# Two directions per matmul and split, copies in scan order, and a buffer per half of F in the second layer's front

**Trace summary.** How to read it: one execution, slowest core, us unless ns; L and a number is a source line. 1 busy time by engine, 2 the same in 40 slices (tenths; PEclk the granted TensorE clock), 3 DMA queues, 4 the chain that set the end, 5 groups by cost and what they waited for, 6 DMA issues and landing times. The chain is left out here.

```text
span 15226.1 us, 151544 instructions
## 1 busy us (share of the span) xinstructions
PE 11083.8 (73%) x35656; PEld 5563.8 (37%) x35656; DVE 12227.0 (80%) x11212; ACT 6946.3 (46%) x8851; POOL 10830.2 (71%) x5782
## 2 busy tenths in 40 slices
PE   6647777777777777766577777777777777769766
PEld 3322222222222222244233333333333333547555
DVE  2349999999999999744599999999999999442455
ACT  6544444444444444434444444444444444413244
POOL 0019999999999999400499999999999999103300
PEclk6769999999999999767799998999999999857865
DMA  3347777778777787542366666666666666354511
GB/s 103 112 104 191 191 197 191 197 190 197 191 191 196 192 197 191 157 118 74 108 187 187 188 186 188 186 186 187 188 187 187 187 187 187 116 136 139 125 52 47
DMA packets 1052461, 2483.01 MB, mean 163 GB/s; under 512 B 290545, under 2 KB 389114, under 8 KB 1033794
## 3 DMA queue, kind: packets, MB, share of 16 engines
q1 hardware_dynamic: 1051585, 2473.45, 60.0%
HBM read 2234.19 MB, written 238.73 MB: 162 GB/s over the span
## 5 line engine op out<-in xcount | busy, mean ns | idle before, releaser
L791 POOL TENSOR_TENSOR l1s_p<-l1s_h,l1s_c 128x704 f32<-128x704 f32 x2304 | 3827.5, 1694 | 125.2 <-PE l1s_psY L630 95.8
L791 POOL TENSOR_TENSOR l0s_p<-l0s_h,l0s_c 128x1024 f32<-128x1024 f32 x1536 | 3579.3, 2350 | 68.5 <-PE l0s_psY L630 62.7
L630 PE MATMUL l1s_psY<-l1s_p,l1s_ident 128*128 128x512 f32 (+1 forms) x9216 | 3442.5, 508 | 99.1 <-DVE l1s_yacc L855 90.4
L630 PE MATMUL l0s_psY<-l0s_p,l0s_ident 128*128 128x512 f32 x6144 | 3197.9, 655 | 120.6 <-DVE l0s_yacc L855 108.6
L722 ACT ACTIVATE l1s_a<-l1s_dt,l1s_A 128x704 f32<-128x704 f32 x2304 | 1954.8, 849 | 2536.4 <-DVE l1s_h L844 2530.5
L722 ACT ACTIVATE l0s_a<-l0s_dt,l0s_A 128x1024 f32<-128x1024 f32 x1536 | 1713.2, 1116 | 2531.5 <-DVE l0s_h L844 2518.6
L630 PEld LDWEIGHTS l1s_psY<-l1s_p,l1s_ident 128*128 128x128 f32 x9216 | 1740.5, 208 | 1666.6 <-issue 1385.1
L844 DVE TENSOR_TENSOR_SCAN l0s_h<-l0s_a,l0s_h,l0s_b 128x1024 f32<-128x1024 f32 x936 | 2170.5, 2338 | 0.0
L844 DVE TENSOR_TENSOR_SCAN l1s_h<-l1s_a,l1s_h,l1s_b 128x704 f32<-128x704 f32 x1248 | 2061.2, 1670 | 0.0
L630 PEld LDWEIGHTS l0s_psY<-l0s_p,l0s_ident 128*128 128x128 f32 x6144 | 1262.1, 209 | 1548.8 <-issue 1257.1
L620 PE MATMUL l1s_psB<-l1s_Bt,l1s_selB 96*128 96x512 bf16 (+1 forms) x3744 | 912.0, 326 | 1187.7 <-DVE l1s_b L829 1095.3
(11 more groups left out here) (312 smaller groups left out, 15756.4 us busy)
## 6 DMA issues: line engine op xcount, KB each, us to landing
l1s_c<-bc SPq DMA_DIRECT2D x2304, 352.0 KB, 3.7
l0s_c<-bc SPq DMA_DIRECT2D x3072, 256.0 KB, 4.3
l1s_brow<-bc SPq DMA_DIRECT2D x432, 352.0 KB, 5.0
l0s_brow<-bc SPq DMA_DIRECT2D x576, 256.0 KB, 5.2
signs<-l0a_sg SPq DMA_DIRECT2D x32, 768.0 KB, 9.7
l0b_S<-signs SPq DMA_DIRECT2D x16, 1536.0 KB, 11.5
a<-l2b_A SPq DMA_DIRECT2D x16, 1536.0 KB, 5.1
l2c_A<-a SPq DMA_DIRECT2D x32, 768.0 KB, 9.1
```

Of the source, the lines that this page charges most:

```text
L630: mm = nc.tensor.matmul(psY[:, x:y], ident[:], p[:, n % PB, x:y], start=(n == 0), stop=(n == N - 1))
L791: nc.gpsimd.tensor_tensor(p[:, n % PB, :], h[:, n, :], c_[:, i % CB, :], ALU.mult).then_inc(p_made, 1)
```

**Timings so far.**

| what | before |
|---|---|
| median of three runs | 15229.78 us |
| the profiled execution's own time | 15228.22 us |
| its span | 15226.1 us |
| mean granted TensorE clock | 0.858 |
| busy over the span: PE, DVE, ACT, POOL | 73%, 80%, 46%, 71% |
| span of the changed stage in the trace | about 6672 to 7438 us |
| busy in that stage: PE, DVE, ACT, POOL | 461.45, 327.99, 300.51, 0.00 us |

**Computes.**

```python
xf = jnp.fft.rfft2(x, axes=(1, 2), norm='ortho')            # 64 x 33 frequencies
x1 = jnp.stack([xf.real, xf.imag], axis=4).reshape(B, H, Wf, 2 * C)
xz = x1 @ in_proj_w.T                                        # 192 -> 768
xc, z = jnp.split(xz, 2, axis=-1)
xc = depthwise 3x3 convolution of xc (384 channels)
xc = jax.nn.silu(xc + conv_b)
x_hw = xc.reshape(B, D, L); x_wh = xc.transpose(0, 1, 3, 2).reshape(B, D, L)
x_hwwh = jnp.stack([x_hw, x_wh], axis=1)
xs = jnp.concatenate([x_hwwh, jnp.flip(x_hwwh, -1)], 1)      # 4 directions
x_dbl = jnp.einsum('bkdl,kcd->bkcl', xs, x_proj_w)           # 384 -> 44 rows per direction
dts, Bs, Cs = jnp.split(x_dbl, [R, R + N], axis=2)           # 12, 16, 16 rows
```

**Modification.** F gets one buffer per half, with a semaphore each, and its loads are issued a whole image ahead. The rows phase takes directions 0 and 1, then 2 and 3, in one matmul each: 108 output rows, the second direction at partition 64, with 20 zero columns of weights between them. Six chunks are now 11 or 10 image rows of 33. Each chunk leaves PSUM in two copies, one per direction, that write the value buffer in scan order. The three casts and two subtractions work on all 108 partitions of a pair. Stores go out per pair. GpSimd clears both value buffers once.

```diff
-    M = 44
+    M, GAP, MP = 44, 64, 108
     ZB = 4
+    ROWS = (0, 11, 22, 33, 44, 54, 64)
+    RC = len(ROWS) - 1
...
-        F = t.sb("F", [128, 32, 96])
+        F = [t.sb(f"F{i}", [128, 32, 96]) for i in range(2)]
...
-        wx = t.sb("wx", [128, 3, 4, M])
+        wx = t.sb("wx", [128, 3, 2, MP])
...
-        val, rest = [t.sb(f"val{i}", [M, LF]) ...], [t.sb(f"rest{i}", [M, LF]) ...]
-        parts = [t.sb(f"parts{i}", [32, 3, LF], BF16) for i in range(2)]
+        val, rest = [t.sb(f"val{i}", [MP, LF]) ...], [t.sb(f"rest{i}", [MP, LF]) ...]
+        parts = [t.sb(f"parts{i}", [MP, 3, LF], BF16) for i in range(2)]
...
+        def in_image_order(v, k):
+            v = v.rearrange("p (w h) -> p h w", h=HF) if k % 2 else v.rearrange("p (h w) -> p h w", w=WF)
             return v[:, ::-1, ::-1] if k >= 2 else v
...  load(b, half)
-                    sp.wait_ge(cols_mm, START + b * 16 + half * 8)
+                    sp.wait_ge(cols_mm, START + b * 16 - 16 + half * 8 + 8)
                     for ri in (1, 0):
-                        sp.dma_start(F[ri * 64:ri * 64 + 64],
+                        sp.dma_start(F[half][ri * 64:ri * 64 + 64],
...
                 load(0, 0)
                 load(0, 1)
+                load(1, 0)
+                load(1, 1)
                 store_z(0)
-                load(1, 0)
                 with sp.Fori(0, 2) as b:
                     store_u(b)
-                    load(b + 1, 1)
+                    load(b + 2, 0)
+                    load(b + 2, 1)
                     store_z(b + 1)
-                    load(b + 2, 0)
                     store_rows(b)
                 store_u(2)
-                load(3, 1)
                 store_z(3)
...  rows on TensorE
-                    for k in range(4):
+                    for k in range(2):
                         for c in range(RC):
...
                             for m in range(3):
-                                mm = nc.tensor.matmul(psM[c % 2][0:M, 0:RW], wx[:, m, k, :], u[:, m, c * RW:(c + 1) * RW],
+                                mm = nc.tensor.matmul(psM[c % 2][0:MP, 0:(ROWS[c + 1] - ROWS[c]) * WF], wx[:, m, k, :], u[:, m, x],
                                                       start=m == 0, stop=m == 2)
...  rows on ScalarE
-                    for k in range(5):
-                        it, q = b * 4 + k, k % 2
-                        if k < 4:
+                    for k in range(3):
+                        it, q = b * 2 + k, k % 2
+                        if k < 2:
...
-                                nc.scalar.activation((rest if k else val)[q][:, c * RW:(c + 1) * RW],
-                                                     psM[c % 2][0:M, 0:RW], ACT.Copy).then_inc(val_made, 1)
+                                for j in range(2):
+                                    o = j * GAP
+                                    ins = nc.scalar.activation(
+                                        in_image_order(val[q][o:o + M, :], 2 * k + j)[:, ROWS[c]:ROWS[c + 1], :],
+                                        psM[c % 2][o:o + M, 0:(ROWS[c + 1] - ROWS[c]) * WF].rearrange("p (h w) -> p h w", w=WF), ACT.Copy)
+                                ins.then_inc(val_made, 1)
                         if k:
                             act.wait_ge(rest_made, START + it)
-                            nc.scalar.activation(parts[1 - q][:, 1, :], rest[1 - q][0:32, :], ACT.Copy).then_inc(mid_made, 1)
-                        if k < 4:
+                            nc.scalar.activation(parts[1 - q][:, 1, :], rest[1 - q][:], ACT.Copy).then_inc(mid_made, 1)
+                        if k < 2:
                             act.wait_ge(val_made, START + it * RC + RC)
-                            if k:
-                                nc.scalar.activation(rows_of(val[q][:], k), order(rest[q][:], k), ACT.Copy).then_inc(in_order, 1)
-                                act.wait_ge(in_order, START + b * 3 + k)
-                            nc.scalar.activation(parts[q][:, 0, :], val[q][0:32, :], ACT.Copy).then_inc(hi_made, 1)
+                            nc.scalar.activation(parts[q][:, 0, :], val[q][:], ACT.Copy).then_inc(hi_made, 1)
...  split on VectorE, twice per image instead of four times
-                    nc.vector.tensor_tensor(rest[q][0:32, :], val[q][0:32, :], parts[q][:, 0, :], ALU.subtract).then_inc(rest_made, 1)
+                    nc.vector.tensor_tensor(rest[q][:], val[q][:], parts[q][:, 0, :], ALU.subtract).then_inc(rest_made, 1)
...
+            @block.gpsimd
+            def _(pool):
+                for i in range(2):
+                    nc.gpsimd.memset(val[i][:], 0.0).then_inc(val_cleared, 1)
```

More of the change, by code:

```diff
@@ L1386, in gated_branch @@
         zt = t.sb("zt", [128, ZB, CP])
-        val, rest = [t.sb(f"val{i}", [M, LF]) for i in range(2)], [t.sb(f"rest{i}", [M, LF]) for i in range(2)]
-        parts = [t.sb(f"parts{i}", [32, 3, LF], BF16) for i in range(2)]
+        val, rest = [t.sb(f"val{i}", [MP, LF]) for i in range(2)], [t.sb(f"rest{i}", [MP, LF]) for i in range(2)]
+        parts = [t.sb(f"parts{i}", [MP, 3, LF], BF16) for i in range(2)]
         psF = [t.ps(f"psF{i}", (96, 4, 2, WF)) for i in range(2)]
@@ L1392, in gated_branch @@
         sem = t.sem
-        weights_loaded, f_loaded, cols_mm, x1_made, proj_mm, pad_made, z_made = map(
-            sem, ("weights_loaded", "f_loaded", "cols_mm", "x1_made", "proj_mm", "pad_made", "z_made"))
-        tap_done, u_made, u_stored, rows_mm, val_made, hi_made, rest_made, mid_made, rest2_made, lo_made, cleared, in_order = map(
+        weights_loaded, cols_mm, x1_made, proj_mm, pad_made, z_made = map(
+            sem, ("weights_loaded", "cols_mm", "x1_made", "proj_mm", "pad_made", "z_made"))
+        tap_done, u_made, u_stored, rows_mm, val_made, hi_made, rest_made, mid_made, rest2_made, lo_made, cleared, val_cleared = map(
             sem, ("tap_done", "u_made", "u_stored", "rows_mm", "val_made", "hi_made", "rest_made", "mid_made", "rest2_made",
-                  "lo_made", "cleared", "in_order"))
+                  "lo_made", "cleared", "val_cleared"))
+        f_loaded = [sem("f_loaded0"), sem("f_loaded1")]
         z_stored, stored = [sem(f"z_stored{i}") for i in range(ZB)], [sem(f"stored{i}") for i in range(2)]
[L1399 to L1405, removed]
+        def in_image_order(v, k):
+            v = v.rearrange("p (w h) -> p h w", h=HF) if k % 2 else v.rearrange("p (h w) -> p h w", w=WF)
             return v[:, ::-1, ::-1] if k >= 2 else v
-        def rows_of(v, k):
-            return v.rearrange("p (a b) -> p a b", b=HF if k % 2 else WF)
         t.start()
@@ L1418, in load @@
                 def load(b, half):
-                    sp.wait_ge(cols_mm, START + b * 16 + half * 8)
+                    sp.wait_ge(cols_mm, START + b * 16 - 16 + half * 8 + 8)
                     for ri in (1, 0):
-                        sp.dma_start(F[ri * 64:ri * 64 + 64],
+                        sp.dma_start(F[half][ri * 64:ri * 64 + 64],
                                      f_in[b, ri * 64 + half * 32:ri * 64 + half * 32 + 32, :].rearrange(
-                                         "k (w c) -> w k c", c=96)).then_inc(f_loaded, 16)
+                                         "k (w c) -> w k c", c=96)).then_inc(f_loaded[half], 16)
                 def store_z(b):
@@ L1438, in store_rows @@
                 def store_rows(b):
-                    for k in range(4):
[L1440 to L1444, removed]
+                    for j in range(2):
+                        sp.wait_ge(lo_made, START + b * 2 + j + 1)
+                        for k in (2 * j, 2 * j + 1):
+                            o = k % 2 * GAP
+                            sp.dma_start(r_out[b, k], val[j][o + 32:o + 44, :]).then_inc(stored[j], 16)
+                            sp.dma_start(bc_out[b, k], val[j][o:o + 32, :]).then_inc(stored[j], 16)
+                            for i in range(3):
+                                sp.dma_start(b_out[b, k, 32 * i:32 * i + 32, :], parts[j][o:o + 32, i, :]).then_inc(stored[j], 16)
                 load(0, 0)
                 load(0, 1)
+                load(1, 0)
+                load(1, 1)
                 store_z(0)
-                load(1, 0)
                 with sp.Fori(0, 2) as b:
                     store_u(b)
-                    load(b + 1, 1)
+                    load(b + 2, 0)
+                    load(b + 2, 1)
                     store_z(b + 1)
-                    load(b + 2, 0)
                     store_rows(b)
                 store_u(2)
-                load(3, 1)
                 store_z(3)
@@ L1465, in _ @@
                 for s in stored:
-                    sp.wait_ge(s, START + 8 * 80)
+                    sp.wait_ge(s, START + 4 * 160)
             @block.tensor
@@ L1475, in project @@
                         if g % 8 == 0:
-                            pe.wait_ge(f_loaded, START + b * 64 + g // 8 * 32 + 32)
```

(34 more changed lines are left out.)

**Forecast.** One ScalarE queue running through every step was taken to bound the changed stage. Savings of 192 (three iterations), 52 (last rows phase) and 11 (first projection) made 255 us: predicted 14,975 us, range 14,935 to 15,010.

**After the run.** Change in run time: -1.6%.

| | before | after |
|---|---|---|
| median | 15224.14 us (4 runs) | 14979.97 us (4 runs, 14978.93 to 14985.90) |
| the profiled execution's own time | 15228.22 us | 14979.12 us |
| its span | 15226.1 us | 14977.2 us |
| first F copy to the table load of the next stage | 740.94 us | 491.56 us |
| granted TensorE clock over the span | 0.858 | 0.860 |

The ratio is 0.9842, with a 95% interval of 0.9825 to 0.9859: 244 us less. The stage alone, from ScalarE's first copy of transformed columns to the table load that opens the scan, is 249.4 us shorter. Upstream the stage begins 5 us later than before, and the rest of the program after it is 4.9 us shorter (7783.57 against 7788.45 us), so the rest of the program is as long as it was within 0.1%.

What follows compares the result with a forecast made beforehand.

Steps and rivals of the forecast that it cites:

- The chain: Rows phase after the convolution frees ScalarE: four casts of 1.96 and two subtractions of 2.35 remain, about 12.7 us.
- Partitions are free: Rows phase, paired directions: casts priced at 1.96 us and subtractions at 2.35; TensorE's cost for chunks unchanged.
- The iteration: Three loop iterations: each loses 53 us of rows phase and 11 us waiting for F's second half, 64; together 192.
- The first projection: First projection, before the loop iterations: gains its own 11 us from the removed wait for F's second half.
- The chunks: Rows phase: twelve paired chunks cost TensorE the same and end at the same 7256.2; copies stay below TensorE's 1.78 us.
- The last rows phase: Last rows phase, no convolution beside it: chain ends 55 us sooner, ten last stores instead of five give back about 3.
- The buffer per half of F: ScalarE's copy at 7178.24: the 11.01 us wait for F's second half goes, and VectorE's convolution comes forward as much.
- The slower end: Whole stage transfer-bound: about 54 MB at 65 GB/s takes 840 us instead of 766, kernel 15,303 us; slower 0.01.
- The clock: TensorE's granted clock, 0.76 in the iteration, may move either way as waits shrink; some 30 us allowed.

**Why the prediction was right, and which of its terms missed.**

The prediction said that one ScalarE chain sets the length of the second layer's front, that halving the rows phase and removing the wait for F's second half would shorten it, and that the kernel would take 14,975 us. It took 14979.97 us, 244 less than the 15224.14 us of the kernel before. The main cause is the pairing: with directions in pairs alone, the separate ordering passes and the single F buffer kept, the kernel took 15060.74 us, 166 less, and its stage 173.0 us less. Adding the ordered copies (each chunk goes from PSUM straight into scan order) shortened the stage by 28.6 us more, and adding the buffer per half of F by another 47.8: 249.4 in all, the stage's whole gain. The mechanism held; three terms of the sum were mis-sized, by 0.5 to 2.3 us each in the last rows phase, and they are named below.

**The chain.** The claim was that after the convolution frees ScalarE only four casts and two subtractions are left, about 12.7 us (4 x 1.96 + 2 x 2.35 make 12.5). The trace of the third loop iteration has 13.1 us (7119.76 to 7132.81), where the kernel before had 65.6. The list was not quite the right one. Five casts and three subtractions run, and the chain goes through three of each: cast, subtraction, the second pair's first subtraction, cast, subtraction, cast, 12.9 us. The cast of the second pair's first bf16 part, which the prediction counted, runs beside VectorE, and one subtraction more is on the chain. That the two lists differ by only 0.4 us is luck, as a cast and a subtraction cost nearly the same. Most of those 65.6 us went to the third and fourth direction, whose chunk copies began at 7279.76 and 7303.18, 23.4 us apart. One such direction was made of 5.9 us of waiting for the stores of the direction two back, 10 us of chunk copies behind TensorE, and 8 to 10 us of casts and ordering. With a set of row buffers for each direction and nothing else changed, the store wait went and an iteration took 10.1 us less; the other 34 of the 44 us that pairs alone take off an iteration are left, by subtraction, to the casts, subtractions and chunks that a second direction no longer needs. No run takes these 34 us apart.

**Partitions are free.** The prediction priced casts and subtractions over 108 partitions as those over 32. The subtraction took 2352 ns instead of 2346, a cast 1.96 us in both. The chunks of the kernel with pairs alone came 1.83 us apart for 363 columns and 108 output rows, those of the kernel before 1.77 us for 352 columns and 44 rows: the same per column. The Trainium skill, page "VectorE: DVE Perf Modes", section "The TRN2 errata", gives an fp32 `tensor_tensor` add as (N+151)/0.96 ns. With the 2112 elements per partition as N that makes an estimate of 2357 ns for these subtractions, and the trace agrees at 32 and at 108 partitions.

**The iteration, said to lose 64 us.** Between the same points the three loop iterations lost 64.8, 63.0 and 63.7 us: 191.5 against a predicted 192. In the third, 11.1 us of the 63.7 are the convolution, which ended 98.2 us into the iteration instead of 109.3 as the loads came forward, and 52.6 are the rows phase behind it; 11 and 53 were predicted. ScalarE's wait for the convolution is still there, 6.2 us instead of 8.0. The first projection, said to gain 11 us, gained 10.8. With the 47.0 of the last rows phase these make the stage's 249.4 us, where the prediction had 255.

**The chunks were said to end where they ended before.** They ended later: from the last z tile to the last copy the twelve chunks took 23.3 us instead of 21.5. A pair's two copies take 1.29 us per chunk, below TensorE's 1.8 as the prediction said, but behind the 1.96 us cast between the pairs ScalarE has to catch up, and TensorE stood 0.92 us for it. In the loop the wait for the convolution hides this; in the last image nothing does.

**The last rows phase, said to lose 52 us after its stores.** It lost 47.0 (107.85 to 60.82), so 5 us were missing. The chunks ended 2.0 us later in the phase than before. The chain behind them took 13.2 us where the prediction had 12.6, some 0.5 more. The stores were the largest miss, 2.3 us: from the last cast's end to the next stage took 14.8 us instead of 9.5, 5.3 more where 3 were allowed. SyncE's queue shows it still issuing at 7187.7, 8.9 us after the last cast, where before it was done in 3.5; from there the next stage took 5.9 us to begin in both kernels (kernel after first, then the kernel before):

```profile
7177.06 2.52 SPq L1442 DMA_DIRECT2D b<-l1b_parts  x3
7179.62 0.69 SPq L1439 DMA_DIRECT2D r<-l1b_val  x1
7180.36 0.57 SPq L1440 DMA_DIRECT2D bc<-l1b_val  x1
7180.98 2.80 SPq L1442 DMA_DIRECT2D b<-l1b_parts  x3
7183.81 0.65 SPq L1439 DMA_DIRECT2D r<-l1b_val  x1
7184.84 0.32 SPq L1440 DMA_DIRECT2D bc<-l1b_val  x1
7185.21 2.53 SPq L1442 DMA_DIRECT2D b<-l1b_parts  x3
```

```profile
7428.19 0.31 SPq L1441 DMA_DIRECT2D r<-l1b_val  x1
7428.55 0.34 SPq L1442 DMA_DIRECT2D bc<-l1b_val  x1
7428.94 2.76 SPq L1444 DMA_DIRECT2D b<-l1b_parts  x3
```

The prediction had allowed 3 us for five more stores. The ten stores took 8.1 us to issue (7179.62 to 7187.74) where five had taken 3.5, which is 4.6 more; the other 0.7 us is that the first pair's last stores were still being issued when the last cast ended at 7178.86.

**The buffer per half of F, said to be worth 11 us per image.** With F back in one buffer and all else as after, the stage was 47.8 us longer, 12 per image. The waits it brings back were 11.4 and 11.2 us in the first two images, as in the kernel before, and 14.3 and 14.7 us in the last two, where the two issues of F's load took SyncE about 6 us instead of 2.6 to 3.0. In those two a pair's stores were issued just ahead of the load; that the stores are the reason is argued and not shown.

**The slower end.** Transfers were the rival: 54 MB held to 65 GB/s. They were carried faster instead, 85 GB/s in the third iteration where it had been 63 and 138 in the last stretch where it had been 66, with a DMA share of 0.28 and 0.52. No bound of 65 GB/s exists here: the traffic had been spread thin by the chain. Only at the very end did the store queue set the time, as said above, and by its issuing.

**The clock.** It was said to move either way by up to 30 us. The third iteration's mean rose from 0.76 to 0.80, and the column transform ran at 1.28 us a group in both kernels. The terms above add up to the stage's gain without a share for the clock; no run measured it by itself.

**What to carry to other kernels.**

Work on few partitions that sits in a serial chain is best stacked on the free partitions: here four rounds of 44 became two of 108, at the same duration for each cast, subtraction and column of a matmul. Sum what is left after the last wait rather than what is removed: the term that counted the remaining instructions behind the convolution came within 0.4 us (12.7 against 13.1), while the tail of stores, for which 3 us more were allowed, took 5.3 more. List what each engine does in turn, too: here a cast was counted that ran beside the chain, and a subtraction on it was left out. When rounds are merged, look at what now arrives together on an issuing queue.

**What the runs showed of the hardware.**

- In the kernel with a set of row buffers per direction TensorE stood 15.2 us through ScalarE's casts, with both PSUM tiles full, and came back at a granted clock of 0.50, 1.2 GHz, then had 0.68 and 1.00 in the stretches that followed. Taking away the 5.9 us wait for stores did not take away this: the third chunk's copy still waited 3.49 us for TensorE. The Trainium skill, page "TensorE: Matmul & The Clock Gate", section "Part 1: The HAM clock gate", has the slow level as the default that activity releases; the 0.50 behind the pause and the 1.00 once matmuls ran again agree.
- An ACTIVATE that walks memory across image rows costs about double: the ordering pass over 2112 elements took 1.95 us when it only reversed and 3.98 when it transposed. A transposing write from PSUM took about 0.8 us for 363 elements where a plain one took 0.47 (kernel before with ordered copies alone).
- The issue of F's load, two DMAs of 768 KB with short runs, took SyncE 2.62 us in the third iteration of the kernel before, with 13 stores in the 21 us ahead of it, and 6.19 in the kernel with pairs, ordered copies and one F, with 23. At the start of the stage, behind four small loads only, it took 4.83 in the kernel before. An issue is not a fixed cost here; what sets it is not shown.
